# The block-diagonal queries of six batches written by small DMAs instead of a GpSimd multiplication

**Trace summary.** The page is one execution under the profiler, slowest core; times in us unless marked ns, Lnnn a source line. Parts: engine busy times, 40 slices in busy tenths (PEclk is TensorE's granted clock), DMA queues, the critical chain, the costliest instruction groups (busy, mean ns, idle before and its releaser), DMA issues. The chain is left out here.

```text
span 557.8 us, 13874 instructions; the slowest of 8 cores (547.1 to 557.8 us)
## 1 busy us (share of the span) xinstructions
PE 449.4 (81%) x5222; PEld 332.1 (60%) x5222; DVE 353.0 (63%) x980; ACT 304.1 (55%) x692; POOL 152.9 (27%) x127
## 2 busy tenths in 40 slices
PE   2594389898798779969798979868995885499996
PEld 0352256666576657747586758656663553387774
DVE  3899286886947576366838783847761315776663
ACT  0352276785566466447656765647773675354331
POOL 1718070261404222150406040602000002344410
PEclk9996697997899897998899989989997898569999
DMA  8739667266039302660059005900591950000000
GB/s 167 226 91 132 118 87 84 91 91 82 2 99 115 47 2 91 88 81 4 21 120 119 5 23 110 126 4 3 127 123 15 317 153 1 1 1 1 1 0 16
DMA packets 19753, 41.63 MB, mean 75 GB/s; under 512 B 11807, under 2 KB 12863, under 8 KB 18791
## 3 DMA queue, kind: packets, MB, share of 16 engines
q1 hardware_dynamic: 19687, 40.73, 41.3%
HBM read 30.82 MB, written 9.77 MB: 73 GB/s over the span
## 5 line engine op out<-in xcount | busy, mean ns | idle before, releaser
L629 ACT ACTIVATE probs<-scores 128x400 f32<-128x400 f32 (+1 forms) x384 | 177.5, 507 | 112.7 <-PE scores L1034 111.6
L954 PE MATMUL slot<-k_r,Qm 128*128 128x480 f32 (+1 forms) x312 | 144.5, 499 | 10.5 <-DVE k_r L698 4.7
L1034 PE MATMUL scores<-Qp,Kp 99*128 99x200 bf16 (+1 forms) x768 | 127.1, 265 | 11.7 <-DMA Qp<-mscr 8.6
L714 DVE TENSOR_REDUCE mx<-slot 128x1 f32<-128x484 f32 x104 | 68.4, 657 | 88.3 <-PE slot L954 87.9
L1048 PE MATMUL o_ps<-probs,V 128*9 128x100 f32 (+1 forms) x3072 | 91.6, 262 | 19.3 <-issue 19.3
L1034 PEld LDWEIGHTS scores<-Qp,Kp 99*128 99x128 bf16 (+1 forms) x768 | 62.3, 107 | 59.4 <-issue 33.5
L1048 PEld LDWEIGHTS o_ps<-probs,V 128*9 128x9 f32 (+1 forms) x3072 | 65.6, 94 | 39.5 <-issue 28.9
L954 PEld LDWEIGHTS slot<-k_r,Qm 128*128 128x128 f32 x312 | 63.3, 210 | 23.3 <-DVE mx L718 9.4
L609 ACT ACTIVATE over<-slot 128x480 f32<-128x480 f32 x104 | 60.1, 578 | 21.4 <-PE slot L954 21.2
L718 DVE CUSTOM_DVE_ANT_0 over<-slot,over 128x480 f32<-128x480 f32 x104 | 67.7, 651 | 3.3 <-PE slot L954 2.9
L504 POOL TENSOR_TENSOR key_space<-key_space 128x480 f32<-128x480 f32 (+1 forms) x24 | 26.6, 1110 | 125.1 <-DVE key_space L702 125.1
(11 more groups left out here) (217 smaller groups left out, 642.6 us busy)
## 6 DMA issues: line engine op xcount, KB each, us to landing
Kp<-kscr SPq DMA_DIRECT2D x48, 361.0 KB
kscr<-key_space SPq DMA_DIRECT2D x8, 1083.0 KB, 5.4
expert_space<-in_f_wgu SPq DMA_DIRECT2D x1, 4096.0 KB, 16.9
ctx<-in_ctxT SPq DMA_DIRECT2D x4, 541.5 KB, 15.3
expert_space<-in_f_w SPq DMA_DIRECT2D x1, 2048.0 KB, 19.8
Qp<-qscr SPq DMA_DIRECT2D x96, 12.5 KB
qscr<-qs SPq DMA_DIRECT2D x8, 75.0 KB, 2.8
rows<-in_rows SPq DMA_DIRECT2D x1, 266.0 KB, 9.3
```

The source lines that it names most:

```text
L629: nc.scalar.activation(probs[0:w, n % NP_], scores[0:w, n % NE, 0:QW], ACT.Exp).then_inc(exped, 1)
L714: now_read(nc.vector.tensor_reduce(mx[:, 0, i:i + 1], src[:, 0:CUT[1]], AX.X, ALU.max), step, kind, n)
L954: last = nc.tensor.matmul(slot[:, 0:CUT[part + 1] - CUT[part]], rounded(Qm[:, j % 2, cols(i // NTH, P)]), rounded(k_r[:, j % 2, CUT[part]: ...
L1034: last = nc.tensor.matmul(scores[0:KW[n], unit % NE, cols(a, 2 * NQ)], Kp[0:ROWS + SH, nb, g, KS[n]:KS[n] + KW[n]], Qp[0:ROWS + SH, nb, co ...
```

**Old kernel.**

| what | value |
|---|---|
| median of 3 runs | 557.79 us (557.75 to 570.83) |
| the profiled execution | 559.62 us |
| its span on the slowest core | 557.8 us (cores 547.1 to 557.8) |
| PE, DVE, ACT, POOL busy | 449.4, 353.0, 304.1, 152.9 us |
| `Qm` multiplications on POOL (L517) | 8 of 2.87 us, 23.0 us in all |
| POOL idle ahead of them, for `q` | 129.0 us |
| granted TensorE clock, mean by core | 0.904 to 0.923 |

**Task.**

```python
x = x + tanh(g_xattn[0]) * cross_attention_0(layernorm(x), ctx)
x = x + tanh(g_ffn[0]) * gated_experts(layernorm(x))       # 16 experts mix Q, K, V and output of a causal attention
x = x + tanh(g_xattn[1]) * cross_attention_1(x, ctx)
x = x + tanh(g_ffn[1]) * swiglu_experts(x)                 # top 2 of 8 experts and a shared one
# cross_attention:
q = (query @ Wq + bq).reshape(B, Nq, H, 8); k, v = ...     # from ctx
out = softmax(q @ k.T * 8 ** -0.5) @ v @ Wo + bo
```

**Patch.** For the six passes from the third on, VectorE rounds `q` into `qd` (the buffer of `headsT`), and SyncE issues 16 DMAs, each moving 8 partitions by 100 floats (3.2 KB) into one diagonal block of `Qm`. The zeros around the blocks are those that the multiplications of the first two passes leave in the two buffers. The products wait for all 16 DMAs. The new issues stand on SyncE between the packing of the next pass and the writing of its maxima (`shift_rows`).

```diff
--- before.py
+++ after.py
@@ -334,6 +334,7 @@
 
         oT, rden, heads = sb("oT", [P, QW]), sb("rden", [NQ, H]), sb("heads", [NQ, D])
         headsT, gated = sb("headsT", [D, NQ]), sb("gated", [NQ, D])
+        qd = headsT
 
         fxn, fxT, ss, frs = sb("fxn", [NQ, D]), sb("fxT", [D, NQ]), sb("ss", [NQ, 1]), sb("frs", [NQ, 1])
         L, L2, cand, chosen, mask, fgate, fex, rw = (
@@ -359,6 +360,7 @@
         w_in, rows_in, experts_in, chain = sem("w_in"), sem("rows_in"), sem("experts_in"), sem("chain")
         k_hi, k_round, k_res, k_split, k_out = (sem(n) for n in ("k_hi", "k_round", "k_res", "k_split", "k_out"))
         qx_ok, q_split, q_out, qm_ok = (sem(n) for n in ("qx_ok", "q_split", "q_out", "qm_ok"))
+        q_round, qd_in = sem("q_round"), sem("qd_in")
         m_ready, m_split, m_out = (sem(n) for n in ("m_ready", "m_split", "m_out"))
         scored, exped, pv_done, o_evac, heads_ok = (
             sem(n) for n in ("scored", "exped", "pv_done", "o_evac", "heads_ok"))
@@ -485,9 +487,20 @@
                         sp.wait_ge(k_out, 16 * PASSES)
                         sp.dma_start(env["wdn"], wdn.rearrange("e (a f) c -> f e a c", a=FC)).then_inc(raw_in, 16)
 
+                def scatter_queries(j):
+
+                    sp.wait_ge(q_round, j - 1)
+                    sp.wait_ge(m_ready, j - 1)
+                    for h in range(H):
+                        rows_of = slice(h * HD, (h + 1) * HD)
+                        sp.dma_start(Qm[rows_of, j % 2, cols(h, NQ)], qd[rows_of, :]).then_inc(qd_in, 16)
+
                 for step in STEPS:
                     if coming(step) is not None:
                         pack(coming(step))
+                    if prep(step) is not None and prep(step) >= 2:
+                        scatter_queries(prep(step))
+                    if coming(step) is not None:
                         shift_rows(coming(step))
                     if prep(step) is not None:
                         write_queries(prep(step))
@@ -512,8 +525,6 @@
                 def spread_queries(step, j):
 
                     wait_read(pool, step, "Q")
-                    if j >= 2:
-                        pool.wait_ge(m_ready, j - 1)
                     nc.gpsimd.tensor_tensor(rounded(Qm[:, j % 2, 0:MROWS].rearrange("p (h c) -> p h c", h=H)),
                                             bm(q32[:], H), bc(heads_of, NQ), ALU.mult).then_inc(qm_ok, 1)
 
@@ -536,7 +547,6 @@
                             split_keys(prep(step))
                         else:
                             split_keys(prep(step))
-                            spread_queries(step, prep(step))
                     if gated_batch(step) is not None:
                         scale_experts(step, gated_batch(step))
                     if step == STEPS[-1]:
@@ -740,10 +750,13 @@
                     j = prep(step)
                     wait_full(dve, step, "Q")
                     if j >= 1:
-                        dve.wait_ge(qm_ok, j)
+                        dve.wait_ge(qm_ok, min(j, 2))
                         dve.wait_ge(q_out, 16 * j)
                     now_read(nc.vector.tensor_scalar(q32[:], slot_of(step, "Q")[:, 0:NQ], bq_sb[:, j // B:j // B + 1],
                                                      HD ** -0.5, ALU.add, ALU.mult), step, "Q")
+                    if j >= 2:
+                        wait_read(dve, step, "Q")
+                        nc.vector.tensor_copy(rounded(qd[:]), q32[:]).then_inc(q_round, 1)
 
                 def query_parts(step):
                     wait_read(dve, step, "Q")
@@ -859,6 +872,7 @@
                         join_heads(step)
                     elif kind == "A":
                         wait_full(dve, step, "A")
+                        dve.wait_ge(qd_in, 16 * H * min(step, PASSES - 2))
                         now_read(nc.vector.tensor_copy(headsT[:], src[:, 0:NQ]), step, "A")
                     elif kind == "W":
                         add_attention(step)
@@ -949,7 +963,9 @@
                                                     wv_sb[:, j // B, :], start=True, stop=True)
                     elif kind in "MN":
                         part = THIRD_OF[i % NTH]
-                        pe.wait_ge(qm_ok, j + 1)
+                        pe.wait_ge(qm_ok, min(j + 1, 2))
+                        if j >= 2:
+                            pe.wait_ge(qd_in, 16 * H * (j - 1))
                         pe.wait_ge(k_round, NTH * j + part + 1)
                         last = nc.tensor.matmul(slot[:, 0:CUT[part + 1] - CUT[part]], rounded(Qm[:, j % 2, cols(i // NTH, P)]),
                                                 rounded(k_r[:, j % 2, CUT[part]:CUT[part + 1]]), start=True, stop=True)
```

**Effect.** Change in run time: +8.4%.

| what | before | after |
|---|---|---|
| median | 557.77 us (4 runs) | 603.26 us (4 runs, 601.07 to 606.33) |
| ratio | | 1.0844, 95% interval 1.0791 to 1.0897 |
| profiled span, slowest core | 557.8 us | 602.1 us |
| granted TensorE clock, mean by core | 0.904 to 0.923 | 0.864 to 0.889 |

A forecast was written before the change was run, and what follows sets the result against it. It took TensorE waiting on VectorE to bound the changed stretch. Products starting 0.9 us later in six steps cost 5 to 6 us; with some given back and possible clock loss, 4 us slower: 562 us, range 550 to 580.

The forecast's parts named there:

- What the change takes away: Units 30 to 40 of six steps: TensorE's wait on VectorE, blocked during GpSimd's multiplication, goes; at most 2.8 us each, 17 in all.
- The chain put in its place: Ahead of the first products: rounding copy 0.4 us, 16 SyncE issues 4.8, landing 1.15; about 6.4 us, products 0.9 us later.
- The dearer row: SyncE's issue of a DMA of 64 small pieces, 0.65 us; at that price each step would lose 6 to 7 us.
- the 597 us: Kernel time predicted if each new SyncE issue took 0.65 us, each step losing 6 to 7 us.
- What follows gives some back: Behind the first products, some time returns because VectorE has finished the query parts and shifts by then; no separate size given.
- Clock: TensorE's idle stretches, longer in the first and last of the six steps, may cost clock; no size given.

**Why the prediction was wrong.**

The prediction was 562 us, within 2%, with 550 to 580 us as its range; the kernel takes 603.26 us, 8.4% more than before (7.9 to 9.0%).

**Main cause.** In six steps the first products with the block-diagonal queries wait for 16 DMAs that SyncE issues one after another, at 0.67 us each: 10.71 us of issues and 1.4 us of landing. From the end of `q` to the first product 12.4 to 12.9 us pass in the six steps of the profiled core, where 5.2 to 5.8 us did before; the differences add up to 42 of the 45 us. With half of the DMAs (the other eight heads keeping older queries) the kernel took 571.7 us; with four larger DMAs, which move four times the bytes and do the whole work, 553.5 us. The number of issues sets the time, not the bytes.

**What the change takes away: right.** The prediction read a 2.79 us VectorE operation under the 2.86 us multiplication, and a transpose waiting 2.82 us behind it, as blockage worth at most 17 us. With the change these are 0.24 and 0.52 us, and with the multiplication taken out and nothing put in its place (the products using older queries) the kernel took 543.5 us, 13 us less than before. The 17 us are six times 2.8; in the first and the last of the six steps of the profiled core before, the transpose waited only 1.4 us. The Trainium skill, "SBUF — State Buffer", section "Summary: rules for kernel authors", says that where VectorE has two SBUF inputs while GpSimd reads SBUF, the second to issue fully blocks until the first finishes. The trace before agrees: the multiplication started at 203.86 us and ended at 206.72, the VectorE operation started at 203.96 and ended at 206.75.

**The chain put in its place: right in its order, wrong in one term, and this is the step that failed.** A rounding copy, 16 issues and a landing were put at 6.4 us, with 0.26 us an issue and 0.04 between, leaning on the cheapest issue in the trace, a DMA of three rows (0.23 us). An issue takes 0.625 us and 0.04 between, so the issues take 10.7 us and not 4.8. The other two terms came out near their estimates: the issues began 0.28 us after `q` (0.4 estimated), and 1.39 us passed from the last issue to the product (1.15). So the products started 6.8 us later than before and not 0.9, with TensorE idle 8.9 us ahead of them and not 3.7. The dearer row that the prediction also named, 0.65 us for a DMA of 64 small pieces, was the nearer one; the 597 us worked out from it is close to the 603 measured, but stood outside the range.

**"What follows gives some back": nearly nothing.** In the step looked at, 10.0 us pass from the first product to the next packing, in place of 10.6.

**What the prediction did not see: SyncE has other work due at the same time.** The maxima of the pass before are ready at 227.74 us in that step, while SyncE is still issuing. In the changed kernel that lateness lies within the products' wait: the maxima are stored at 232.29 us, the products start at 233.59, and on no core does TensorE stand idle ahead of the first scores of the next step. It would have cost by itself, though: with the same 16 DMAs into a spare buffer and no product waiting for them the kernel took 570.2 us, 27 us more than without them. With the same DMAs issued in the middle of the step it took 544.6 us, so the issues are harmless as such. As means of the eight cores, the late issues made it 22.8 us longer than those in the middle: TensorE idled 13.6 us more, 12.5 us of it ahead of the first scores, which waited for their shift rows, and was busy 9.2 us longer with the same instructions at a lower clock (0.917 against 0.937 while busy). These 27 us are not a part of the changed kernel's 45, since no first scores wait there.

**Clock.** The prediction said that longer idling may cost clock, and gave it no figure of its own. The granted clock by core fell from 0.904 to 0.923 to 0.864 to 0.889. Of the 44.6 us that the cores' profiled executions are longer by on average, 37.9 us are idle time of TensorE (106.4 us before, 144.3 after) and 6.7 us are busy time for the same 5222 matrix instructions (445.9 and 452.6 us). While TensorE was busy the granted clock was 0.923 before and 0.909 after, and busy time times clock is 411 us in both, so the 6.7 us go with the lower clock.

**What to carry to other kernels.**

Here 16 small DMAs on one queue were a serial instruction stream of 10.7 us: price such a chain as the number of issues times the duration of an issue of the nearest form in the trace, and where rows differ by a factor of three, put the dearer one into the range. Fewer and larger transfers, even with zeros in them, can win over exact ones: 4 DMAs of 51 KB in place of 16 of 3.2 KB saved 50 us. Before putting issues on a queue, look at what that queue has due at that moment; with no product waiting for them, 16 issues cost nothing in the middle of the step and 27 us at its end.

**What the runs showed of the hardware.**

- The time of an issue of SyncE did not go by rows or bytes. 8 rows of 400 B between SBUF buffers took 0.625 us, 32 rows of 1600 B took 0.576, and the load of three scratch rows from device memory took 0.23, while that of 64 pieces of 200 B in the packing took 0.65. Why some forms cost so much more was not tried, and stays open.
- An issue right behind the burst is slower too: the store of the maxima took 0.52 to 0.58 us behind the 16 issues and 0.32 us in the other steps of the same kernel.
- The Trainium skill, "DMA: Bandwidth & Descriptors", section "Issuing engines are not separate DMA queues", calls the sequencer's time to start a DMA usually small relative to the DMA itself. For these transfers the trace differs: one issue took 0.625 us, against 1.4 us from the end of the last issue to the product that waited, and with 16 of them in a row the issues were 10.71 us of the chain. The measurement decides.
